# A chain of squares in contiguous tensors, other chunks for VectorE and GpSimd, and sums issued behind the next products

## The chip, the cores and the metric

One Trainium2 chip, all 8 cores. Each core runs the same program on 2 of the 16 batch elements; nothing is exchanged between them. A time is the device time of the slowest core, in microseconds. Lower is better.

## What is computed

Tokens come from a state-space kernel (256 rows of 256 positions for each batch element), 128 text rows are put behind them, and an attention layer and a mixture-of-experts layer follow. The change touches only the first part, of which the reference is:

```python
dtA = A * dt[:, None]
dA = (1.0 + dtA / 2) / (1.0 - dtA / 2)
C_term = C * B[None]
log_dA = jnp.log(dA)
V = jnp.exp(log_dA[:, :, None] * jnp.arange(L))       # powers 0..255 of dA
K = 2.0 * jnp.einsum('chn,hnl->chl', C_term, V).real
```

with H = 256 rows, N = 64 states, L = 256, and `C` taken from the input `x`. All of it is complex arithmetic in float32.

## The kernel before

The program has two blocks with a barrier of all engines between them. The first computes K, the second everything else. Inside a block each engine has its own stream, written by hand; semaphores order them.

**How K is tiled.** The 128 partitions hold 2 halves of 64 states, the free dimension 128 channels. The power 16a + w of dA is split: `VR`, `VI` hold the powers w = 0 to 15 for each channel (layout channel by power, so one power is every 16th element, a lane), `GR`, `GI` hold C_term times the powers 16a, for a = 0 to 15 and 2 batch elements. K is then a sum over the states, which TensorE does: for each channel one matmul with `ZR` against `GR` and one with `ZI` against `GI` (`ZR`, `ZI` are copies of V with the halves kept apart), both into `kps` in PSUM. TensorE's loop takes four channels at a time (L609 to L616).

**VectorE's stream.** First dt and dA (up to L391), then squares by repeated squaring: `power(n)` is lane n of VR and VI, for n = 2, 4, 8; then `steps_of`, the powers 16 to 128, already contiguous (L482 to L541). Between them lane 3, the lanes 5 to 7 and, at L542, the lanes 9 to 15 ("the products of nine": 7 x 128 = 896 elements an instruction). A complex product is `products` (four multiplications, L401) and `sums` (one subtraction, one addition, L408). `held_...` are copies in PSUM. Lane 0 is set to 1 and 0 by two memsets in VectorE's stream (L507, L508).

**G.** `own_times` (L472) is a wait, the products, a wait for them and the sums. It fills G for VectorE's own channels, `OWN` = 84 of 128: three levels over all 84 (a = 0, 1, 2 to 3), then, chunk by chunk of `DVE_CHUNKS`, a = 4 to 7 (8 elements a channel) and a = 8 to 15 (16 elements a channel). GpSimd does the same for the other 44 channels in two chunks, `POOL_CHUNKS`; it starts when VectorE has all steps (`at_steps`). `PE_CHUNKS` is the order in which TensorE takes the chunks; it waits for each (`at_own`, `at_pool`) before its first channel.

**The end of the block.** VectorE rounds and reduces some angles (`whole_turns`, `part_turns`, 1.55 us), then waits for `k_full`, all of TensorE's chunks, and transposes `kps` into `image` (L562). ScalarE meanwhile copies V into Z (`place`), splits weights, and takes a sine. Its stream is otherwise idle in two stretches: from 8 us, when it has the exponential, to the first `place` at 23.5, and from 43 to 57.8.

Of the kernel before, what the change touches and what calls it, by code (L numbers as in the profile page):

```python
# [11 lines left out]
P = 128  # L12
CORES = 8
BATCH, HID, NST = 16 // CORES, 256, 64
# [11 lines left out]
HALVES = HID // P  # L26
# [3 lines left out]
OWN = 84  # L30
DVE_CHUNKS = ((0, 24), (24, 36), (60, 24))
POOL_CHUNKS = ((84, 28), (112, 16))
# [3 lines left out]
    (1, "DVE", DVE_CHUNKS[1]),  # L36
    (2, "DVE", DVE_CHUNKS[2]),
    (1, "POOL", POOL_CHUNKS[1]),
# [121 lines left out]
def fusion_kernel(nc, ssm, c_ri, log_dt, txt, rby, qk_bias, rows, freq, w_up, w_down, w_small, ident_c, out):  # L160
# [4 lines left out]
    with ctx:  # L165
# [57 lines left out]
        at_root, at_steps, at_own, at_pool = [], [], [], []  # L223
        zeros_set, powers_placed = sem("zeros_set"), sem("powers_placed")
# [6 lines left out]
        with tok:  # L231
# [7 lines left out]
            quarter = sb("quarter", [P, 1], f32, tok)  # L239
            VR, VI = sb("VR", [P, P, POW], f32, tok), sb("VI", [P, P, POW], f32, tok)  # L240
# [50 lines left out]
            with nc.Block() as block:  # L291
# [15 lines left out]
                @block.scalar  # L307
                def _(act):
                    def place(lo, hi):

                        for z, v, sign in ((ZR, VR, 1.0), (ZI, VI, -1.0)):
                            for half in range(HALVES):
                                rows_h = slice(half * NST, (half + 1) * NST)
                                act.activation(z[rows_h, :, half, lo:hi], v[rows_h, :, lo:hi], ACT.Copy, scale=sign) \  # L314
                                    .then_inc(powers_placed, 1)

                    act.dma_start(par[NST:P, 0, :], log_dt[P:2 * P].partition_broadcast(NST)).then_inc(dt_in, 16)
                    act.dma_start(scal[:, 5:8], rby.partition_broadcast(P)).then_inc(scal_in, 16)
                    act.dma_start(qkb[:, :, :], qk_bias).then_inc(rby_in, 16)
                    act.dma_start(row_b[:, :, :].rearrange("p n d -> p (n d)"), rows.partition_broadcast(P)) \  # L320
                        .then_inc(rby_in, 16)
                    act.memzero(ZI[:, :, :, :].rearrange("p j h w -> p (j h w)")).then_inc(zeros_set, 1)
                    act.wait_ge(ssm_in, 16)
                    act.activation(par[:, 1, :], par[:, 1, :], ACT.Exp).then_inc(inv_exp, 1)
                    act.wait_ge(zeros_set, 2)
                    act.wait_ge(powers_low, 1)
                    place(0, POW // 2 + 1)
                    act.wait_ge(scal_ready, 1)
                    act.wait_ge(cst_in, 32)
                    act.activation(turns[:, :, 0, :], frq[:, :, :], ACT.Identity, scale=scal[:, C_FREQ:C_FREQ + 1])  # L330
                    act.activation(turns[:, :, 1, :], frq[:, :, :], ACT.Identity, scale=scal[:, C_FREQ:C_FREQ + 1],
                                   bias=quarter[:, :]).then_inc(angle, 1)
                    act.wait_ge(small_in, 16)
                    for n, factor in ((0, C_LOGIT), (3, C_OUT)):
                        part = ws_raw[:, n * WMAT:(n + 1) * WMAT]
                        act.activation(part, part, ACT.Identity, scale=scal[:, factor:factor + 1]) \
                            .then_inc(small_scaled, 1)
                    act.wait_ge(small_scaled, 2)
                    act.activation(ws_h[:, :], ws_raw, ACT.Copy).then_inc(hi_small, 1)


                    act.wait_ge(powers_whole, 1)
                    place(POW // 2 + 1, POW)

# [997 lines left out]
```

## Time and profile before

| | |
|---|---|
| three runs | 250.74, 263.75, 249.82 us; median 250.74 |
| profiled execution | 249.59 us; slowest core (5) has a span of 247.6 |
| spans of the 8 cores | 243.7 to 247.6 us |
| first block | 0 to 61.4 us: VectorE busy for 54, TensorE's 128 channels between 44.9 and 59.7 |
| second block | 61.4 to 247.6 us: TensorE over 90% busy |
| weights by DMA | queued by 6.6 us, all in before 31 |

The profile is one execution, taken on the slowest core. A timeline row is one instruction or several alike in a run (x8); it has start, busy time, engine, line, operation, output <- inputs, and in brackets the idle time before it and what ended it. "issue" stands for idle time in which the engine waited for nothing that the profile shows.

### The profile page before, as it was taken

How to read it: one execution, taken by the hardware profiler on the slowest of the kernel's cores; microseconds unless marked ns; L12 is line 12 of the kernel's file. 1: busy time of each engine (PE TensorE's matmuls, PEld its weight loads, DVE VectorE, ACT ScalarE, POOL GpSimd, SP SyncE). 2: the span in 40 equal slices, each digit the busy share in tenths (PEclk: the TensorE clock that was granted, in tenths of full speed). 3: DMA queues.
4: the chain of work that ended last, by engine and by line, in shares of the span. 5: the costliest groups of instructions: out<-in, count | busy, mean ns of one | idle time of the engine just before them, and what ended most of it. 6: DMA issues, size and time to landing. Idle time of an engine off the chain costs nothing.

```text
span 247.3 us, 4610 instructions; the slowest of 8 cores (243.7 to 247.6 us)
## 1 busy us (share of the span) xinstructions
PE 178.6 (72%) x1689; PEld 137.2 (55%) x1689; DVE 167.4 (68%) x427; ACT 131.2 (53%) x197; POOL 111.1 (45%) x132
## 2 busy tenths in 40 slices
PE   0000000435799998988999989896999999999993
PEld 0000000434595753433334534795998999999993
DVE  3999999996898899999986673418773622222221
ACT  5201989002549646665779597623447644444440
POOL 6000599910999426666620110026453464444441
PEclk9999999965799999999999999997999999999999
DMA  3999500000036072000000000044232051432101
GB/s 84 312 324 323 159 0 0 3 3 3 5 121 260 3 281 106 2 5 2 6 1 0 5 0 1 7 115 140 66 117 76 0 168 29 153 101 68 63 0 64
DMA packets 8181, 19.65 MB, mean 79 GB/s; under 512 B 1152, under 2 KB 4960, under 8 KB 7776
## 3 DMA queue, kind: packets, MB, share of 16 engines
q1 hardware_dynamic: 7648, 18.81, 23.4%
q10 hardware_dynamic: 512, 0.56, 0.6%
q8 instruction: 13, 0.21, 0.4%
q14 instruction: 8, 0.07, 0.1%
HBM read 13.72 MB, written 0.84 MB: 59 GB/s over the span
## 4 chain that ended last, share of the span: by engine, by line
PE 53%; DVE 9%; ACT 4%; DMA 4%; POOL 2%; issue 2%; ACTq 0%; DVEq 0%
PE ring L1166 9%; PE ring L1110 7%; PE ring L1111 7%; PE ring L1112 7%; PE av_ps L1183 5%; ACT probs L827 4%; PE side L1110 3%; PE side L1111 3%; PE side L1112 3%; DVE m_neg L988 3%; DMA gates<-gate_dram 2%; PE av_ps L1111 2%; PE av_ps L1112 2%; PE av_ps L1110 2%; DMA gate_dram<-gate_t 1%
## 5 line engine op out<-in xcount | busy, mean ns | idle before, releaser
L1057 POOL TENSOR_TENSOR act_l<-gated,act_h 128x384 fp32r<-128x384 f32 x36 | 36.9, 1028 | 55.2 <-ACT act_h L780 55.1
L876 DVE TENSOR_TENSOR gated<-gated,gates 128x384 f32<-128x384 f32 x32 | 19.0, 597 | 41.4 <-ACT gated L769 35.7
L988 DVE TENSOR_REDUCE m_neg<-ring 128x2 f32<-128x768 f32 x48 | 44.2, 951 | 3.5 <-PE ring L1166 2.4
L827 ACT ACTIVATE probs<-ring 128x768 f32<-128x768 f32 x48 | 37.9, 810 | 14.7 <-PE ring L1166 10.8
L614 PE MATMUL kps<-GR,ZR 128*32 128x32 f32 x256 | 7.3, 240 | 49.3 <-DVE GI L411 49.3
L1166 PE MATMUL ring<-QK 64*128 64x384 f32 x192 | 33.9, 408 | 4.3 <-ACT probs L827 2.8
L614 PEld LDWEIGHTS kps<-GR,ZR 128*32 128x32 f32 x256 | 6.8, 154 | 49.6 <-issue 44.8
L1110 PE MATMUL ring<-dn_h,act_h 128*128 128x256 f32 x108 | 31.0, 287 | 2.4 <-POOL act_l L1057 2.4
L1166 PEld LDWEIGHTS ring<-QK 64*128 64x128 f32 x192 | 16.3, 184 | 28.3 <-issue 12.1
L780 ACT ACTIVATE act_h<-gated 128x384 fp32r<-128x384 f32 x36 | 18.8, 523 | 24.8 <-DVE gated L876 23.6
L1111 PE MATMUL ring<-dn_l,act_h 128*128 128x256 f32 x108 | 30.8, 285 | 0.0
L1112 PE MATMUL ring<-dn_h,act_l 128*128 128x256 f32 x108 | 30.6, 283 | 0.0
L1110 PEld LDWEIGHTS ring<-dn_h,act_h 128*128 128x128 f32 x108 | 20.6, 191 | 2.8 <-ACT act_h L780 2.7
L1183 PE MATMUL av_ps<-probs,v_aug 128*32 128x384 f32 x192 | 20.5, 498 | 0.8 <-ACT probs L827 0.7
L1112 PEld LDWEIGHTS ring<-dn_h,act_l 128*128 128x128 f32 x108 | 20.8, 193 | 0.0
L1111 PEld LDWEIGHTS ring<-dn_l,act_h 128*128 128x128 f32 x108 | 20.7, 191 | 0.0
L215 POOL TENSOR_TENSOR dn_l<-dn_raw,dn_h 128x512 fp32r<-128x512 f32 x9 | 11.3, 1274 | 10.9 <-DVE m_split L998 10.9
L215 POOL TENSOR_TENSOR up_l<-up_raw,up_h 128x512 fp32r<-128x512 f32 x9 | 11.3, 1279 | 8.7 <-DVE m_split L998 8.7
L769 ACT ACTIVATE gated<-side 128x384 f32<-128x384 f32 x18 | 8.8, 491 | 11.0 <-PE side L1112 10.8
L314 ACT ACTIVATE ZR<-VR 64x1152 f32<-64x1152 f32 (+1 forms) x4 | 4.5, 1114 | 16.2 <-DVE mark L514 15.5
L769 ACT ACTIVATE gated<-av_ps 128x384 f32<-128x384 f32 x18 | 8.8, 491 | 7.3 <-PE av_ps L1112 7.2
L1110 PE MATMUL side<-hT_h,up_h 128*128 128x384 f32 x36 | 12.6, 350 | 0.1
(238 smaller groups left out, 454.4 us busy)
## 6 DMA issues: line engine op xcount, KB each, us to landing
gates<-gate_dram SPq DMA_DIRECT2D x16, 384.0 KB, 3.6
up_raw<-in_w_up SPq DMA_DIRECT2D x1, 2304.0 KB, 16.6
dn_raw<-in_w_down SPq DMA_DIRECT2D x1, 2304.0 KB, 23.0
QK<-qk_h SPq DMA_DIRECT2D x8, 192.0 KB, 2.4
QK<-qk_h SPq DMA_DIRECT2D x4, 384.0 KB, 2.7
QK<-qk_l SPq DMA_DIRECT2D x8, 192.0 KB, 2.4
ws_raw<-in_w_small SPq DMA_DIRECT2D x1, 1040.0 KB, 10.1
out<-h SPq DMA_DIRECT2D x2, 384.0 KB, 2.5
```

Of the source, the lines that this page charges most:

```text
L215: return eng.tensor_tensor(l, raw, h.bitcast(f32), ALU.subtract)
L769: act.activation(gated[:, u % 3, :], up_ps[u % 2][:, 0:TOK], ACT.Gelu).then_inc(gelu_done, 1)
L780: act.activation(act_h[:, u % 3, :], gated[:, u % 3, :], ACT.Copy).then_inc(hi_done, 1)
L827: read(act.activation(probs[:, r % NP], psum(what, n, b).rearrange("p (e n) -> p e n", e=2)[:, :, 0:TOK], ACT.Exp), what, n, b, 2)
L876: dve.tensor_tensor(gated[:, u % 3, :], gated[:, u % 3, :], gates[at % GATE_RING][:, q % 2, :], ALU.mult) \
L988: read(dve.tensor_reduce(m_neg[b][:, n // NT // PART, n % NT, :, n // NT % PART], psum(what, n, b).rearrange("p (e n) -> p e n", e=2)[:, : ...
L1057: pool.tensor_tensor(act_l[:, u % 3, :], gated[:, u % 3, :], act_h[:, u % 3, :].bitcast(f32), ALU.subtract).then_inc(lo_done, 1)
L1110: pe.matmul(to, a[0], w[0], start=first, stop=False, **more)
L1111: pe.matmul(to, a[0], w[1], start=False, stop=False, **more)
L1112: return pe.matmul(to, a[1], w[0], start=False, stop=last, **more)
L1166: ins = pe.matmul(psum(what, n, b)[:, e * BANK:e * BANK + TOK], left[rows_e], right[rows_e, p, :], start=True, stop=True)
L1183: ins = pe.matmul(av_ps[32 * j:32 * j + 32, 0:TOK], v_aug[b][:, i, 4 * g + j, :], probs[:, (r + j // 2) % NP, j % 2, :], start=i == 0, sto ...
```

## The change

The squares go into tensors of their own, `chain_r` and `chain_i`, [128, 4, 128], where each power is contiguous; ScalarE copies the lanes 1, 2, 4 and 8 from there into VR and VI (`lanes_set`), and VectorE waits for them before it uses them as a group. Lane 0 is set by GpSimd at its start. VectorE has 80 channels in chunks of 32, 28 and 20, GpSimd 48 in 28 and 20, and TensorE takes GpSimd's last chunk ahead of VectorE's. In the chunks, VectorE issues the next chunk's products between a product and its sums; since the cross products share their room, `products` takes the count that it must wait for (`read`) before it writes them.

```diff
-OWN = 84
-DVE_CHUNKS = ((0, 24), (24, 36), (60, 24))
-POOL_CHUNKS = ((84, 28), (112, 16))
+OWN = 80
+DVE_CHUNKS = ((0, 32), (32, 28), (60, 20))
+POOL_CHUNKS = ((80, 28), (108, 20))
...
     (1, "DVE", DVE_CHUNKS[1]),
+    (1, "POOL", POOL_CHUNKS[1]),
     (2, "DVE", DVE_CHUNKS[2]),
-    (1, "POOL", POOL_CHUNKS[1]),
...
+            chain_r, chain_i = (sb(name, [P, 4, P], f32, tok) for name in ("chain_r", "chain_i"))
...
-                    dve.tensor_tensor(VR[:, :, 1], num, rd, ALU.mult)
-                    step(dve.scalar_tensor_tensor(VI[:, :, 1], bh, 2.0, rd, ALU.mult, ALU.mult))
+                    dve.tensor_tensor(chain_r[:, 0], num, rd, ALU.mult)
+                    step(dve.scalar_tensor_tensor(chain_i[:, 0], bh, 2.0, rd, ALU.mult, ALU.mult))
+                    at_chain.append(count[0])
...
-                    def products(o, a, m, x, y):
+                    def products(o, a, m, x, y, read=2):
 
                         counted(dve.tensor_tensor(o[0], a[0], m[0], ALU.mult))
+                        after(read - 1)
                         counted(dve.tensor_tensor(x, a[1], m[1], ALU.mult))
                         counted(dve.tensor_tensor(o[1], a[0], m[1], ALU.mult))
+                        after(read)
                         return counted(dve.tensor_tensor(y, a[1], m[0], ALU.mult))
...
                     def power(n):
+                        return tuple(part[:, n.bit_length() - 1, :] for part in (chain_r, chain_i))
+
+                    def lane(n):
                         return tuple(part[:, :, n] for part in V)
...
                     third_factors()
                     after(third)
+                    dve.wait_ge(lanes_set, 4)
                     five = powers(V, 5, 8)
...
-                    dve.memset(VR[:, :, 0], 1.0)
-                    dve.memset(VI[:, :, 0], 0.0)
...
+                    dve.wait_ge(lanes_set, 8)
                     nine = powers(V, 9, POW)
...
-                    for first, size in DVE_CHUNKS:
-                        own_times(ahead(4, 8, first, size), ahead(0, 4, first, size),
-                                  own_steps(2, 4 * BATCH, first, size))
-                        own_times(ahead(8, 16, first, size), ahead(0, 8, first, size),
-                                  own_steps(3, 8 * BATCH, first, size))
-                        at_own.append(count[0])
...
+                    after(count[0])
+                    o, a, m = fourth(DVE_CHUNKS[0])
+                    crossed = products(o, a, m, *crossing(0, o))
+                    after(crossed)
+                    fours = sums(o, *crossing(0, o))
+                    for n, chunk in enumerate(DVE_CHUNKS):
+                        more = DVE_CHUNKS[n + 1:n + 2]
+                        for other in more:
+                            o, a, m = fourth(other)
+                            crossed = products(o, a, m, *crossing(0, o), fours)
+                        after(fours)
+                        o8, a8, m8 = eighth(chunk)
+                        eights = products(o8, a8, m8, *crossing(1, o8), at_own[-1] if n else fours)
+                        for other in more:
+                            after(crossed)
+                            fours = sums(o, *crossing(0, o))
+                        after(eights)
+                        at_own.append(sums(o8, *crossing(1, o8)))
...
+                    for n in range(4):
+                        act.wait_ge(dve_step, at_chain[n])
+                        for part, z in ((VR, chain_r), (VI, chain_i)):
+                            act.activation(part[:, :, 1 << n], z[:, n, :], ACT.Copy).then_inc(lanes_set, 1)
+                    act.wait_ge(zeros_set, 4)
+                    act.wait_ge(lanes_set, 8)
                     act.wait_ge(powers_low, 1)
                     place(0, POW // 2 + 1)
...
+                    pool.memset(VR[:, :, 0], 1.0).then_inc(zeros_set, 1)
+                    pool.memset(VI[:, :, 0], 0.0).then_inc(zeros_set, 1)
                     pool.memset(ZR[:, :, :, :], 0.0).then_inc(zeros_set, 1)
```

On VectorE, the first chunk of before, all of it (24 channels; 128x24x8 is a = 4 to 7, 128x24x16 is a = 8 to 15):

```order
L403 TENSOR_TENSOR GR<-GR,held 128x24x8 [waits dve_step]
L404 TENSOR_TENSOR cross<-GI,held 128x192
L405 TENSOR_TENSOR GI<-GR,held 128x24x8
L406 TENSOR_TENSOR cross<-GI,held 128x192
L410 TENSOR_TENSOR GR<-GR,cross 128x24x8 [waits dve_step]
L411 TENSOR_TENSOR GI<-GI,cross 128x24x8
L403 TENSOR_TENSOR GR<-GR,held 128x24x16 [waits dve_step]
L404 TENSOR_TENSOR cross<-GI,held 128x384
L405 TENSOR_TENSOR GI<-GR,held 128x24x16
L406 TENSOR_TENSOR cross<-GI,held 128x384
L410 TENSOR_TENSOR GR<-GR,cross 128x24x16 [waits dve_step]
L411 TENSOR_TENSOR GI<-GI,cross 128x24x16
```

and in the changed program the same place, from just behind the products of the first chunk's a = 4 to 7 (32 channels):

```order
L369 TENSOR_TENSOR GR<-GR,cross 128x32x8 [waits dve_step]
L370 TENSOR_TENSOR GI<-GI,cross 128x32x8
L360 TENSOR_TENSOR GR<-GR,held 128x28x8
L362 TENSOR_TENSOR cross<-GI,held 128x224 [waits dve_step]
L363 TENSOR_TENSOR GI<-GR,held 128x28x8
L365 TENSOR_TENSOR cross<-GI,held 128x224 [waits dve_step]
L360 TENSOR_TENSOR GR<-GR,held 128x32x16 [waits dve_step]
L362 TENSOR_TENSOR cross<-GI,held 128x512 [waits dve_step]
L363 TENSOR_TENSOR GI<-GR,held 128x32x16
L365 TENSOR_TENSOR cross<-GI,held 128x512 [waits dve_step]
L369 TENSOR_TENSOR GR<-GR,cross 128x28x8 [waits dve_step]
L370 TENSOR_TENSOR GI<-GI,cross 128x28x8
```

The second chunk's products and sums (28x8) now stand between the first chunk's products and its sums, and the second and fourth product each carry a wait.

On TensorE, the end of the block before (32x32 is one matmul's output block, x4 four channels) begins its last chunk so:

```order
L614 MATMUL kps<-GR,ZR 32x32 x4
L614 MATMUL kps<-GI,ZI 32x32 x4
L614 MATMUL kps<-GR,ZR 32x32 [waits pool_step]
L614 MATMUL kps<-GR,ZR 32x32 x3
L614 MATMUL kps<-GI,ZI 32x32 x4
L614 MATMUL kps<-GR,ZR 32x32 x4
```

and in the changed program so:

```order
L655 MATMUL kps<-GR,ZR 32x32 x4
L655 MATMUL kps<-GI,ZI 32x32 x4
L655 MATMUL kps<-GR,ZR 32x32 [waits dve_step]
L655 MATMUL kps<-GR,ZR 32x32 x3
L655 MATMUL kps<-GI,ZI 32x32 x4
L655 MATMUL kps<-GR,ZR 32x32 x4
```

The last chunk waits for VectorE and has five groups of four channels, where it waited for GpSimd and had four groups; the number of instructions from the start of the block to its end is the same.

## Rows read from the trace of the kernel before

**Rows 1.** VectorE's timeline, core 5; start us, us, engine line op out<-in [idle before].
```profile
59.76 1.31 DVE L562 STREAM_TRANSPOSE image<-kps 128x512 f32<-128x512 f32 x2 [2.00 <-PE kps L614]
```

**Rows 2.** TensorE's timeline, core 5, 44 to 60 us; same columns.
```profile
44.86 0.34 PE L614 MATMUL kps<-GR,ZR 128*32 128x32 f32 x8 [44.86 <-DVE GI L411]
...
47.52 0.34 PE L614 MATMUL kps<-GI,ZI 128*32 128x32 f32 x8
51.45 0.27 PE L614 MATMUL kps<-GR,ZR 128*32 128x32 f32 x8 [3.59 <-DVE GI L411]
...
53.19 0.31 PE L614 MATMUL kps<-GI,ZI 128*32 128x32 f32 x4
55.23 0.32 PE L614 MATMUL kps<-GI,ZI 128*32 128x32 f32 x4 [1.73 <-issue]
56.34 0.34 PE L614 MATMUL kps<-GR,ZR 128*32 128x32 f32 x8 [0.79 <-DVE GI L411]
...
57.96 0.31 PE L614 MATMUL kps<-GI,ZI 128*32 128x32 f32 x4
58.96 0.27 PE L614 MATMUL kps<-GI,ZI 128*32 128x32 f32 x2 [0.69 <-issue]
```

**Rows 3.** The page's groups: L614's matmuls and weight loads; busy, mean ns.
```profile
L614 PE MATMUL kps<-GR,ZR 128*32 128x32 f32 x256 | 7.3, 240 | 49.3 <-DVE GI L411 49.3
...
L614 PEld LDWEIGHTS kps<-GR,ZR 128*32 128x32 f32 x256 | 6.8, 154 | 49.6 <-issue 44.8
```

**Rows 4.** DMA view of 46:48, 52:54, 56:58, GB/s in 40 slices of 0.05 us.
```profile
GB/s 0 0 0 0 0 0 0 0 0 0 0 0 0 0 0 328 0 0 0 0 0 0 0 0 0 0 0 0 0 0 0 0 0 0 0 0 0 0 0 0
...
GB/s 0 0 0 0 0 0 0 0 0 0 0 0 0 328 0 0 0 0 0 0 0 0 0 0 0 0 0 0 0 0 0 0 0 0 0 0 0 0 0 0
...
GB/s 0 0 0 0 0 0 328 0 0 0 0 0 0 0 0 0 0 0 0 0 0 0 0 0 0 0 0 0 0 0 0 0 0 0 0 0 0 0 0 0
```

**Rows 5.** TensorE's timeline, core 3.
```profile
54.91 0.33 PE L614 MATMUL kps<-GI,ZI 128*32 128x32 f32 x4 [1.35 <-issue]
```

**Rows 6.** VectorE's timeline, core 5, the chain of squares.
```profile
14.12 0.37 DVE L415 TENSOR_TENSOR VR<-VR 128x128 f32<-128x128 f32 x1
14.41 0.36 DVE L416 TENSOR_TENSOR X<-VI 128x128 f32<-128x128 f32 x1
...
21.95 0.40 DVE L417 SCALAR_TENSOR_TENSOR step_i<-VR,VI 128x128 f32<-128x128 f32 x1
...
22.60 0.38 DVE L510 TENSOR_SCALAR kps<-VR 128x128 f32<-128x128 f32 x1
...
23.46 0.29 DVE L415 TENSOR_TENSOR step_r<-step_r 128x128 f32<-128x128 f32 x1
23.67 0.28 DVE L416 TENSOR_TENSOR X<-step_i 128x128 f32<-128x128 f32 x1
```

**Rows 7.** VectorE's timeline, core 5, the first chunk.
```profile
39.86 0.35 DVE L403 TENSOR_TENSOR GR<-GR,held 128x192 f32<-128x192 f32 x1
40.13 0.35 DVE L404 TENSOR_TENSOR cross<-GI,held 128x192 f32<-128x192 f32 x1
...
40.66 0.36 DVE L406 TENSOR_TENSOR cross<-GI,held 128x192 f32<-128x192 f32 x1
41.05 0.35 DVE L410 TENSOR_TENSOR GR<-GR,cross 128x192 f32<-128x192 f32 x1
...
41.70 0.55 DVE L403 TENSOR_TENSOR GR<-GR,held 128x384 f32<-128x384 f32 x1
42.17 0.56 DVE L404 TENSOR_TENSOR cross<-GI,held 128x384 f32<-128x384 f32 x1
...
44.16 0.55 DVE L411 TENSOR_TENSOR GI<-GI,cross 128x384 f32<-128x384 f32 x1
```

**Rows 8.** GpSimd's timeline, core 5, its second chunk.
```profile
44.10 0.40 POOL L578 TENSOR_TENSOR GR<-GR,step_r 128x128 f32<-128x128 f32 x1
...
49.50 0.73 POOL L585 TENSOR_TENSOR GI<-GI,Y 128x256 f32<-128x256 f32 x1
```

More of the change, by code:

```diff
@@ L305, in _ @@
                     sp.wait_ge(cst_in, 32)
[L307 to L343, printed above, removed]
-                    act.wait_ge(large_in, 32)
-                    act.activation(dn_flat[0], dn_raw, ACT.Copy)
-                    act.wait_ge(angle, 3)
-                    act.activation(pe_tab[:, :, :].rearrange("p i (f s) -> p i s f", s=2), turns[:, :, :, :], ACT.Sin,
-                                   scale=-TWO_PI)
@@ L485, in _ @@
                     z2 = square_difference(power(2), aside(0))
+                    at_chain.append(z2)
                     after(z2)
@@ L488, in _ @@
                     second_factors()
-                    third = products(power(3), power(1), power(2), aside(2), aside(3))
+                    third = products(lane(3), power(1), power(2), aside(2), aside(3))
                     after(crossed)
                     z4 = square_difference(power(4), aside(1))
+                    at_chain.append(z4)
                     after(third)
-                    third = sums(power(3), aside(2), aside(3))
+                    third = sums(lane(3), aside(2), aside(3))
                     after(z4)
@@ L502, in _ @@
                     z8 = square_difference(power(8), aside(0))
+                    at_chain.append(z8)
                     after(fifth)
@@ L550, in _, with fourth, eighth, crossing @@
                     own_times(ahead(2, 4, 0, OWN), ahead(0, 2, 0, OWN), own_steps(1, 2 * BATCH, 0, OWN))
[L551 to L556 removed]
+                    def fourth(chunk):
+                        return (ahead(4, 8, *chunk), ahead(0, 4, *chunk), own_steps(2, 4 * BATCH, *chunk))
+                    def eighth(chunk):
+                        return (ahead(8, 16, *chunk), ahead(0, 8, *chunk), own_steps(3, 8 * BATCH, *chunk))
+                    def crossing(of, o):
+                        at, width = ((0, BANK // 2), (BANK, BANK))[of]
+                        return tuple(room(cross[:, at + n * width:at + (n + 1) * width], o[0]) for n in range(2))
+                    after(count[0])
[16 more added lines that the diff above has]
+                        at_own.append(sums(o8, *crossing(1, o8)))
                     whole_turns()
```

41 lines of the change are left out of this document (39 added, 2 removed).

## The prediction

> **What bounds the kernel now.** I read the page first for the shape, then TensorE's timeline between 44 and 62 us, then the timelines of VectorE and GpSimd ahead of it. The change lies wholly in the first of the two blocks, which ends when VectorE transposes `kps` at 59.76 us after a wait on TensorE [rows 1]. What follows uses the result of those transposes and nothing that the change touches, so I take every microsecond that the transposes move as one that the end moves.
>
> TensorE's own timeline is where to look. A row of eight records is one side (ZR or ZI) of four channels, and rows stand 0.107 us apart in all three stretches, so a channel costs 0.053 us. The first 52 channels run without a break from 44.86 to 47.63. The next 36 start when VectorE's second chunk is ready at 51.45, but TensorE stops in the middle of the last row, at 53.19, and goes on at 55.23; the releaser is "issue", that is, nothing that the profile shows. The last 40 start with VectorE's last chunk at 56.34 and stop again in the middle of a row, at 57.96, until 58.96, again "issue" [rows 2]. The two stops are exactly 32 channels apart (channel 86.5 and channel 118.5). TensorE has 256 matmul records and 256 weight loads for each side of 128 channels, 8 instructions a channel [rows 3], so the stops are 256 instructions apart. The instruction queue's transfers stand beside them: one packet each in the slices at 46.75, 52.65 and 56.35, each 328 GB/s for 0.05 us, 16.4 KB, which is 256 instructions of 64 B [rows 4]. So TensorE runs out of instructions: one block ends at 22.5, 54.5, 86.5 and 118.5 channels.
>
> When is a block asked for? The packet at 52.65 is 1.1 us after the engine entered the block at 54.5 (its wait ended at 51.45), the one at 56.35 is 1.1 us after it entered the block at 86.5 (55.23). The missing instructions arrive 2.6 us after the packet both times. So entering a block starts the fetch of the next, and the next is there 3.73 us after (55.23 to 58.96). On core 3 the engine resumed at 54.91 instead of 55.23 [rows 5], so 3.4 us there. The packet at 46.75 belongs to the entry at 22.5; it was hidden by the wait for VectorE's second chunk. So the block bounds itself twice over: VectorE must deliver the second chunk, and then two fetches pass one behind the other before the last nine channels can run.
>
> **The change, part by part.** (1) Contiguous chain. A 128-element operation that reads one lane of VR/VI costs 0.29 us start to start (14.12 to 14.41), one on contiguous tensors 0.21 (23.46 to 23.67) [rows 6]. I count 21 operations between 12.5 and 23 us that lose the strided read: 19 of the chain and the two copies to `held_eighth`. 21 x 0.075 is 1.6 us. The two memsets leave VectorE: from L417 at 21.95 to the copy at 22.60 are 0.65 us [rows 6], against 0.28, so 0.37 more. Two exposed ends get shorter by 0.1 in all. Sum 2.05 us, by which everything from the products of nine on, and GpSimd's start, comes earlier. Its lower bound is 0.4 (the memsets alone, if the reads weren't what cost), its upper 2.4. ScalarE's eight lane copies run while ScalarE is otherwise waiting; the lanes 1 and 2 are needed some 3 us after VectorE has them, lanes 4 and 8 some 6 us after. No row has such a copy; at even 0.6 us each (the longest short ScalarE work I would allow) they stay hidden.
>
> (2) Fewer own channels. An operation costs 0.065 + n/960 us: 0.27 for 192 elements, 0.47 for 384 [rows 7]. Four channels less in the three common levels (8, 8 and 16 elements less, six operations each) give 0.2 us.
>
> (3) Sums behind products. A wait for the instruction just ahead costs 0.12 us (40.66 to 41.05 is 0.39 where 0.27 is due) [rows 7]; 12 such waits stand in the chunks now, 3 remain. But the first chunk is now 32 channels, and the next chunk's four products and two sums stand ahead of its last sums. It was 4.85 us from its first instruction to its last's end (39.86 to 44.71). Now: 6 operations of 256 elements (0.332 each), 6 of 512 (0.598), 6 of 224 (0.298), a wait and the tail, 7.59 us. It starts at 39.86 - 2.05 - 0.2 = 37.61 and **ends at 45.20, half a microsecond later than the 44.71 of now**. The second chunk follows at 49.8 (51.4 now), the last at 52.3 (56.3 now). VectorE itself thus gains 4 us.
>
> (4) GpSimd starts 2.05 earlier with four channels more, 1.4 us of work by its rows (6.1 us for 16 channels' last two levels, three quarters of the elements) [rows 8]; its second chunk is ready at 49.6 (50.2 now).
>
> (5) TensorE's order. The last piece is now VectorE's 20 channels, not 40 of two engines. Number and place of instructions stay, so blocks still end at 22.5, 54.5, 86.5 and 118.5. But the block that ends at 54.5 now lies in the stretch that runs freely: 60 channels are released at 45.2. Follow it on core 5: the entry at 22.5 comes with its packet 2.04 us after the first chunk's end (44.71 to 46.75), the instructions 2.6 later, so channel 54.5 waits until 45.20 + 4.64 = 49.84, though TensorE could be there at 48.3. Then 3.73 to channel 86.5 (53.57), 3.73 to channel 118.5 (57.30), and 0.80 from there to the transposes (58.96 to 59.76): **58.1 us, 1.65 earlier than now**. VectorE's second chunk (49.8), GpSimd's second (49.6, wanted at 53.6) and VectorE's last (52.3, wanted at 54.7) all lie in time. On cores with 3.4 us the same sum gives some 2.0 us less. I take 1.7.
>
> The sum goes against the profiled execution's own 249.6 us and gives 247.9. The runs shown have a median of 250.74, but one is 263.75; the other two have their middle at 250.3, and 250.3 - 1.7 = **248.6 us**.
>
> **The rivals.**
> A: the fetches do not hold TensorE, since most of them are hidden. Then channels 60 to 87 run from 49.8 to 51.3, GpSimd's 20 to 52.4, the last 20 to 53.8, the turns of VectorE end there too, and the transposes start at 53.8: 5.9 us less, 244.4. Against it stand two stops in one execution, with releaser "issue" [rows 2], and the same on other cores [rows 5]; for it only that 52 channels ran through once. The Trainium skill, Runtime: NRT & Kernel Launch, section Instruction fetch mechanics, says that the sequencer fetches the next block of 256 instructions while it executes the current one and that the cost of a crossing is mostly hidden. The rows have the block size but not the hiding (stops of 1.7 and 0.7 us); by that rule alone the time would be rival A's. 8 in 100.
> B: the block at 54.5 is already there when TensorE comes, so only two fetches chain. It enters at 48.2, goes on at 86.5 at 51.9, at 118.5 at 55.6; transposes at 56.4, 3.3 less, 247.0. For it: nothing in the rows shows a stop at 54.5. Against: the packet at 46.75 would then have no use. 12 in 100.
> C, the other side: the waits that the change puts ahead of the second and fourth product. They name instructions long finished, which cost nothing now where such a wait stands; but if each held VectorE until the instruction ahead had ended, it would cost 0.12. 18 of them stand ahead of the first chunk's end: 2.2 us, the end at 47.4, and three fetches later the transposes at 60.3, 0.5 after now: 250.8. It turns slower once the first chunk ends after 46.85, at 0.09 a wait. 7 in 100.
> D: the strided lanes were not what cost, so the chain gains 0.4 only: first chunk 46.85, transposes at 59.75, no change, 250.3. 5 in 100.
> The rest, 68 in 100, is the forecast, 247.9 to 249.3 by fetches of 3.4 or 3.73 us and half a microsecond in the sum.
>
> **Numbers.** Cores of one execution that leave the block together end up to 3 us apart (243.7 to 247.6 us spans), so the second block adds about 1 us of scatter. The range takes in B at the low end and C at the high: 246.6 to 250.6. A measurement of this kernel can tell 2%, 5 us. Faster by more than that is rival A and luck with B, 0.09; slower by more needs C and a second block that goes wrong, 0.02; within 2% 0.89.
>
> **What would show it.** Of the chain: 0.21 us start to start at L374 to L380 and the products of nine starting near 25.45. Of VectorE: its first chunk done at 45.2, its last at 52.3. Of the fetches: a new stop of TensorE some 1.5 us long at channel 54.5, a stop of 2 us at 86.5 and one of 2 us at 118.5, 3.4 to 3.7 us apart, all "issue", and transposes at 58.1 waiting for TensorE although VectorE's turns ended at 53.8. No stop at 54.5 means B; no stop at all A. I am wrong if TensorE's instructions per channel or the fetch's latency change, or if the first chunk's end moves by more than 0.5 us.

## The result, and the profile after

| | before | after |
|---|---|---|
| median on the same chip | 249.87 us (six runs) | 247.82 us, 247.57 to 248.46 (six runs) |
| ratio of the runs | | 0.9921, 95% interval 0.9899 to 0.9944 |
| profiled execution, slowest core's span | 249.59, 247.6 (core 5) | 247.57, 245.4 (core 2) |
| start of the transposes, by core | 59.16 to 59.77, mean 59.53 | 57.89 to 58.87, mean 58.15 |

The change gains 2.05 us, 0.8% (0.6 to 1.0). One run of before, 263.75 us, fell in a slower state that this program shows now and then, and is left out of the ratio; without it the median of before is 249.82 and the gain 2.00 us. The forecast was 248.6 us from a start of 250.3, a ratio of 0.9932; it lies in the interval.

The page of the kernel after, its span, the busy times and TensorE's two groups of the first block (the last bracket is the idle time before them and what ended it):

```profile
span 245.4 us, 4619 instructions; the slowest of 8 cores (242.3 to 245.4 us)
...
PE 178.8 (73%) x1689; PEld 137.0 (56%) x1689; DVE 164.1 (67%) x425; ACT 133.8 (55%) x205; POOL 113.1 (46%) x134
...
L655 PE MATMUL kps<-GR,ZR 128*32 128x32 f32 x256 | 7.6, 242 | 45.6 <-DVE GI L370 45.6
...
L655 PEld LDWEIGHTS kps<-GR,ZR 128*32 128x32 f32 x256 | 7.1, 156 | 45.6 <-issue 45.6
```

The number of instructions for the 128 channels is what it was [rows 3]. TensorE's timeline of core 2, 45 to 60 us, answers to [rows 2]; "issue" is a wait for nothing that the profile shows:

```profile
45.64 0.34 PE L655 MATMUL kps<-GR,ZR 128*32 128x32 f32 x8 [45.64 <-DVE GI L370]
...
48.51 0.34 PE L655 MATMUL kps<-GI,ZI 128*32 128x32 f32 x4
50.20 0.27 PE L655 MATMUL kps<-GI,ZI 128*32 128x32 f32 x2 [1.35 <-issue]
...
53.92 0.27 PE L655 MATMUL kps<-GI,ZI 128*32 128x32 f32 x2 [1.79 <-issue]
...
57.38 0.27 PE L655 MATMUL kps<-GI,ZI 128*32 128x32 f32 x2 [1.52 <-issue]
...
59.80 2.47 PE L1231 MATMUL av_ps<-ws_h 128*128 128x512 f32 x5 [1.67 <-PEq L292]
```

The whole first block of TensorE now hangs on its instructions. After the first chunk's wait ends at 45.64 it never waits for data again: three stops in the middle of a row, 3.72 and 3.46 us from one to the next, and no stop for VectorE's later chunks. The stop in the first stretch (48.51 to 50.20) is new; it stands inside the 32 + 28 channels that are released together, where the forecast put it. The instruction queue's packets stand beside the stops as they did before [rows 4]: one each at 47.55, 51.55 and 54.95 us on this core, and TensorE goes on 2.65, 2.37 and 2.43 us after them.

A word on counting. The program has two blocks; an instruction block is another thing, 256 instructions that are fetched together. A row of eight records stands for eight matmuls and their eight weight loads, so 16 rows make one instruction block, and the first stop stands behind row 27.5 (27 full rows and half a row), instruction 440. At 8 instructions a channel that is channel 55, and the next two are 87 and 119. The prediction calls them 54.5, 86.5 and 118.5; the half channel is 0.03 us and changes nothing in its sums.

VectorE's timeline of core 2, rows of the start, the chain, the products of nine, the chunks and the transposes [rows 1, 6, 7]:

```profile
4.33 0.42 DVE L321 TENSOR_SCALAR t<-par 128x128 f32<-128x128 f32 x1 [4.33 <-DMA par<-in_log_dt]
4.79 0.23 DVE L322 TENSOR_SCALAR t<-t 128x128 f32<-128x128 f32 x1
...
14.10 0.29 DVE L374 TENSOR_TENSOR chain_r<-chain_r 128x128 f32<-128x128 f32 x1
14.31 0.28 DVE L375 TENSOR_TENSOR X<-chain_i 128x128 f32<-128x128 f32 x1
...
25.75 1.07 DVE L360 TENSOR_TENSOR VR<-VR,kps 128x896 f32<-128x896 f32 x1
...
37.91 0.42 DVE L360 TENSOR_TENSOR GR<-GR,held 128x256 f32<-128x256 f32 x1
...
44.82 0.68 DVE L370 TENSOR_TENSOR GI<-GI,cross 128x512 f32<-128x512 f32 x1
...
49.46 0.61 DVE L370 TENSOR_TENSOR GI<-GI,cross 128x448 f32<-128x448 f32 x1
...
52.11 0.48 DVE L370 TENSOR_TENSOR GI<-GI,cross 128x320 f32<-128x320 f32 x1
...
53.10 0.96 DVE L431 SCALAR_TENSOR_TENSOR X<-X 128x768 f32<-128x768 f32 x1
58.18 1.31 DVE L551 STREAM_TRANSPOSE image<-kps 128x512 f32<-128x512 f32 x2 [4.12 <-PE kps L655]
```

The first chunk is ready at 45.50, the second at 50.07, the last at 52.59. VectorE has done all at 54.06 and waits 4.12 us for TensorE (2.00 before). A chain instruction takes 0.21 us start to start, as the contiguous ones did before [rows 6].

GpSimd's timeline of core 2, its first memsets and the last instruction of its second chunk [rows 8], and a lane copy in ScalarE's:

```profile
0.74 0.31 POOL L627 MEMSET VR<- 128x128 f32 x1 [0.29 <-POOLq L1376]
0.90 0.36 POOL L628 MEMSET VI<- 128x128 f32 x1
1.11 3.56 POOL L629 MEMSET ZR<- 128x4096 f32 x1
...
49.07 0.87 POOL L624 TENSOR_TENSOR GI<-GI,Y 128x320 f32<-128x320 f32 x1
```

```profile
14.10 0.42 ACT L575 ACTIVATE VR<-chain_r 128x128 f32<-128x128 f32 x1 [0.60 <-DVE chain_r L380]
```

### The profile page after: what moved, and what is told of

It reads as the page before. It is cut to its first block, busy times and chain, and to the rows that moved or that the text cites. A ratio compares the mean times of both kernels' runs of the same rounds, so it can differ in the third digit from the quotient of the medians.

```text
span 245.4 us, 4619 instructions; the slowest of 8 cores (242.3 to 245.4 us)
## 1 busy us (share of the span) xinstructions
PE 178.8 (73%) x1689; PEld 137.0 (56%) x1689; DVE 164.1 (67%) x425; ACT 133.8 (55%) x205; POOL 113.1 (46%) x134
## 4 chain that ended last, share of the span: by engine, by line
PE 50%; DVE 10%; ACT 5%; DMA 3%; POOL 3%; issue 3%; DVEq 0%; ACTq 0%
PE ring L1207 9%; PE ring L1151 7%; PE ring L1152 6%; PE ring L1153 6%; PE av_ps L1224 5%; ACT probs L868 4%; PE side L1151 3%; DVE m_neg L1029 3%; PE side L1152 3%; PE side L1153 3%; DMA gates<-gate_dram 2%; PE av_ps L1152 2%; PE av_ps L1153 2%; PE av_ps L1151 2%; DVE h L989 1%
## 5 line engine op out<-in xcount | busy, mean ns | idle before, releaser
L1098 POOL TENSOR_TENSOR act_l<-gated,act_h 128x384 fp32r<-128x384 f32 x36 | 37.0, 1030 | 53.8 <-ACT act_h L821 53.8
L917 DVE TENSOR_TENSOR gated<-gated,gates 128x384 f32<-128x384 f32 x32 | 19.7, 620 | 38.9 <-ACT gated L810 34.0
L1151 PE MATMUL av_ps<-hT_h,up_h 128*128 128x384 f32 x36 | 12.4, 344 | 0.0
L1152 PE MATMUL side<-hT_l,up_h 128*128 128x384 f32 x36 | 12.2, 339 | 0.0
```

Source lines behind the costliest of these rows:

```text
L917: dve.tensor_tensor(gated[:, u % 3, :], gated[:, u % 3, :], gates[at % GATE_RING][:, q % 2, :], ALU.mult) \
L1098: pool.tensor_tensor(act_l[:, u % 3, :], gated[:, u % 3, :], act_h[:, u % 3, :].bitcast(f32), ALU.subtract).then_inc(lo_done, 1)
L1151: pe.matmul(to, a[0], w[0], start=first, stop=False, **more)
L1152: pe.matmul(to, a[0], w[1], start=False, stop=False, **more)
```

## The experiments

The theory: the transposes come when TensorE has passed the first end of an instruction block (channel 55) and a row of fetches behind it, each asked for when TensorE enters the block before. So what counts is what lets TensorE pass the first ends early: in the kernel after VectorE's first chunk, in the kernel before its second. The rivals: that the data of the later chunks count (then the shorter VectorE stream is the gain), that the fetches are another engine's wait in disguise, and that the strided lanes were not the cost. Every comparison is made against the kernel before on the same chip (medians of 249.43 to 249.78 us). "Mean of the transposes" is over the 8 cores of one profiled execution; in most of these one to three cores got their `log_dt` late and run 0.2 to 0.9 us behind the others from the first instruction on, so means of different kernels can be compared to 0.1 or 0.2 us, not better.

### The two halves of the change apart

The contiguous chain alone (with ScalarE's lane copies and the two memsets of lane 0 on GpSimd), with the chunks, the order and the sums of before:

```diff
 (the kernel before)
+            chain_r, chain_i = (sb(name, [P, 4, P], f32, tok) for name in ("chain_r", "chain_i"))
...
+                    for n in range(4):
+                        act.wait_ge(dve_step, at_chain[n])
+                        for part, z in ((VR, chain_r), (VI, chain_i)):
+                            act.activation(part[:, :, 1 << n], z[:, n, :], ACT.Copy).then_inc(lanes_set, 1)
```

> The kernel before with the contiguous chain alone (ScalarE's lane copies, GpSimd's memsets), with the old chunks, 84 channels and the old order of products and sums. Theory: the first chunk is ready at 42.6 and the second at 49.3, 2.1 us earlier than before; two fetches follow the second chunk as before, so the transposes come at 57.7 and the time is 2.1 us below before, 247.8: all of the change's gain or a little more. Rival (each part brings its share of VectorE's 4 us, and the chain's half of them half of the gain): transposes near 58.8, time near 248.8.

The chunks, their order and the sums behind the products alone, with the strided chain:

```diff
 (the kernel before)
-OWN = 84
-DVE_CHUNKS = ((0, 24), (24, 36), (60, 24))
-POOL_CHUNKS = ((84, 28), (112, 16))
+OWN = 80
+DVE_CHUNKS = ((0, 32), (32, 28), (60, 20))
+POOL_CHUNKS = ((80, 28), (108, 20))
...
+                        eights = products(o8, a8, m8, *crossing(1, o8), at_own[-1] if n else fours)
```

> The kernel before with the other parts alone: 80 and 48 channels, the new chunks, the new order of TensorE, the sums behind the next products; the chain of squares stays strided. Theory: VectorE's first chunk is ready at 47.5 and three fetches are counted from it (4.65 + 2 x 3.73 + 0.8), transposes at 60.4, 0.7 later than before although VectorE's last chunk is ready 1.9 us earlier; time 250.4. Rival (VectorE's last chunk or TensorE's order sets the end): transposes 2 us or more earlier than before, time 248.

Measured: the chain alone 247.62 us, ratio 0.9917 (0.9900 to 0.9934), mean of the transposes 57.89; the chunks alone 249.86 us, 1.0013 (1.0000 to 1.0026), 59.84. TensorE's rows that begin after a wait, core 3, first of the chain alone, then of the chunks alone:

```profile
43.16 0.33 PE L630 MATMUL kps<-GR,ZR 128*32 128x32 f32 x8 [43.16 <-DVE GI L368]
...
49.76 0.27 PE L630 MATMUL kps<-GR,ZR 128*32 128x32 f32 x8 [3.60 <-DVE GI L368]
...
53.24 0.32 PE L630 MATMUL kps<-GI,ZI 128*32 128x32 f32 x4 [1.80 <-issue]
...
54.64 0.33 PE L630 MATMUL kps<-GR,ZR 128*32 128x32 f32 x8 [1.08 <-DVE GI L368]
```

```profile
47.34 0.34 PE L639 MATMUL kps<-GR,ZR 128*32 128x32 f32 x8 [47.34 <-DVE GI L413]
...
51.62 0.27 PE L639 MATMUL kps<-GI,ZI 128*32 128x32 f32 x2 [1.07 <-issue]
...
55.34 0.27 PE L639 MATMUL kps<-GI,ZI 128*32 128x32 f32 x2 [1.79 <-issue]
...
58.80 0.27 PE L639 MATMUL kps<-GI,ZI 128*32 128x32 f32 x2 [1.52 <-issue]
```

The chain carries the whole gain; both kernels came within 0.6 us of what was expected of them. The chunks alone make VectorE done earlier and TensorE's first channel 2.5 us later (47.34 against 44.86 on core 5 of before), and three fetches in a row eat all that the later chunks gained. What follows: the contiguous chain is worth its microseconds wherever the chunks lie (1.64 us at the transposes with the old chunks, 59.53 to 57.89, and 1.69 with the new, 59.84 to 58.15; rival D falls), and the rest of the change is worth nothing. How much of it is the strided reads and how much the memsets that left VectorE was not run apart; the rows have 0.21 us for 0.29 at each operation of the chain.

### Another chunk first

GpSimd's first chunk is ready at 42.67 in the kernel after, 2.8 us ahead of VectorE's, and stood second.

```diff
 PE_CHUNKS = (
-    (0, "DVE", DVE_CHUNKS[0]),
     (0, "POOL", POOL_CHUNKS[0]),
+    (0, "DVE", DVE_CHUNKS[0]),
```

> The changed kernel with TensorE taking GpSimd's first chunk (28 channels, ready at 42.7 us) ahead of VectorE's first (32, ready at 45.5); nothing else. Theory (three fetches one behind the other, the first asked for when TensorE passes channel 22.5): the first is asked for 2.8 us earlier, channel 54.5 finds its instructions at 47.3, VectorE's second chunk (50.1) sets when 86.5 is passed, about 51.1, and one fetch of 3.73 us follows: transposes at 55.6 instead of 58.2, time about 2.6 us below the changed kernel, 245.3. Rival (TensorE's own work or VectorE's last chunk sets the end): the same 60 channels wait for the same two chunks, so nothing moves, 247.8.

Measured: 247.34 us, 0.9909 (0.9879 to 0.9939), with the transposes at 55.4 to 56.2 (mean 55.74), 2.4 us earlier than in the kernel after and where the theory had them. The time did not follow: 245.3 was expected, and the ratio moved by 0.3 us only. In this execution seven cores had spans of 240.0 to 243.1 us and core 2 had 246.2. The windows of core 2, the columns being busy time and number of instructions by engine, then TensorE's granted clock, the DMA share and GB/s:

```profile
60.00:64.00 4.00, 2.25 (x10) 1.53 (x8) 3.20 (x7) 0.99 (x2) 3.85 (x6) 0.50 0.01 2
64.00:68.00 4.00, 4.00 (x13) 3.44 (x12) 3.29 (x12) 0.70 (x3) 3.92 (x5) 0.50 0.00 0
```

and the first of them on core 5:

```profile
60.00:64.00 4.00, 2.85 (x11) 2.03 (x10) 3.02 (x6) 0.84 (x3) 3.94 (x4) 0.50 0.01 2
```

Core 1 has 1.00 in both windows and a span of 240.2 us. But core 5, with 0.50 and then 0.67 (and 0.50 already from 57 us on), has 240.8, and core 0, with the same two numbers, 242.6. So the lower clock there is not by itself what made core 2 reach 246.2. The same program was run again:

> The kernel of e1_pool_first once more, beside the two above on one chip: its transposes came at 55.4 to 56.2 as the theory said, but the slowest core gained only 0.5 us over the changed kernel. Theory: the mean over the cores keeps the 2 us or more (244.3 to 242.3 in the first look), and the slowest core loses it where TensorE starts the second block at its lower clock; time 246.5 to 247.3. Rival: the slowest core of the first look was an accident; time 245.3.

Measured: 245.71 us, 0.9859 (0.9829 to 0.9889), transposes 55.4 to 56.0, mean 55.69. That is the rival's side (245.3) and outside the 246.5 to 247.3 of the theory with the clock: what held the slowest core in the first four runs came back in one of six (247.25), on another chip, and its cause stays open. The two intervals overlap; the step in the first block is the same in both, 2.4 us. Whether the kernel before gains by the same edit tells if it is the order itself or the first end of an instruction block that it moves:

```diff
 (the kernel before)
 PE_CHUNKS = (
-    (0, "DVE", DVE_CHUNKS[0]),
     (0, "POOL", POOL_CHUNKS[0]),
+    (0, "DVE", DVE_CHUNKS[0]),
```

> The kernel before with GpSimd's first chunk ahead of VectorE's first on TensorE, nothing else. Theory: in the kernel before, the fetches are counted from VectorE's second chunk, since channel 54.5 lies in it; the order of the first two changes nothing, transposes at 59.2 to 59.8 as before, ratio 1.00. Rival (taking GpSimd's chunk first is worth something by itself): about 1 us less or more.

Measured: 249.22 us, 0.9993 (0.9978 to 1.0008), mean of the transposes 59.64 against 59.53. TensorE, core 3:

```profile
44.12 0.34 PE L614 MATMUL kps<-GR,ZR 128*32 128x32 f32 x8 [44.12 <-POOL GI L585]
...
51.43 0.33 PE L614 MATMUL kps<-GR,ZR 128*32 128x32 f32 x8 [4.31 <-DVE GI L411]
...
54.75 0.32 PE L614 MATMUL kps<-GI,ZI 128*32 128x32 f32 x4 [1.18 <-issue]
```

There GpSimd's chunk is hardly earlier than VectorE's (TensorE starts at 44.12, against 44.83 on core 3 of before), and channel 55 waits for VectorE's second chunk anyway (51.43, against 51.42), so nothing moves. The order pays only where it brings forward an end of an instruction block.

### The ends of the blocks moved

184 instructions that do nothing, put ahead of TensorE's first channel, so that the instruction blocks end 23 channels earlier:

```diff
+                    for _ in range(184):
+                        pe.nop("pad")
                     pe.wait_ge(powers_placed, 4 * HALVES)
```

> The changed kernel with 184 instructions that do nothing in front of TensorE's first matmul, so that a block of 256 instructions ends just there and the next ones at channels 32, 64 and 96. They run in the first microseconds. Theory: the block with the first matmul is entered long before VectorE's first chunk, so the fetch behind it is done; two fetches are left, for 64 and 96, asked for at about 46.9 and 50.6, and 32 channels follow the last: stops at channels 64 and 96, none at 32, transposes near 56.3, time 1.9 us below the changed kernel, 245.9, with more instructions. If the wait of the first matmul stands ahead of the block's end, three fetches remain and the transposes come near 58.5. Rival (the stops are no instruction fetch): they stay at channels 54.5, 86.5 and 118.5, and nothing moves.

Measured: 249.20 us, 0.9981 (0.9967 to 0.9994). The first forecast, two fetches, no stop at channel 32 and 245.9 us, missed: there are three stops, which is the case of the first wait standing ahead of the block's end, with transposes near 58.5. TensorE, core 3:

```profile
45.64 0.34 PE L657 MATMUL kps<-GR,ZR 128*32 128x32 f32 x8 [45.64 <-DVE GI L370]
...
49.03 0.34 PE L657 MATMUL kps<-GR,ZR 128*32 128x32 f32 x8 [1.45 <-POOL Y L620]
...
52.76 0.33 PE L657 MATMUL kps<-GR,ZR 128*32 128x32 f32 x8 [1.79 <-issue]
...
56.21 0.33 PE L657 MATMUL kps<-GR,ZR 128*32 128x32 f32 x8 [1.52 <-issue]
...
59.97 2.47 PE L1233 MATMUL av_ps<-ws_h 128*128 128x512 f32 x5 [1.82 <-PEq L292]
```

184 instructions are 11.5 rows of 16. The first stop, in the middle of the 28th row in the kernel after, now stands behind the 16th, which is channel 32, and the next two each 16 rows on, with the same data, the same matmuls and the same times between them. The instruction queue's packets moved too. Here is the first, GB/s in 40 slices of 0.05 us: in the kernel after (core 2, from 46.5 us on), and in this one (core 3, from 45 us on):

```profile
GB/s 0 0 0 0 0 0 0 0 0 0 0 0 0 0 0 0 0 0 0 0 0 328 0 0 0 0 0 0 0 0 0 0 0 0 0 0 0 0 0 0
```

```profile
GB/s 0 0 0 0 0 0 0 0 0 0 0 0 0 0 0 0 0 0 0 0 0 0 0 0 0 0 0 0 0 0 0 328 0 0 0 0 0 0 0 0
```

It comes at 46.55 us where it came at 47.55, and the others at 50.00, 53.75 and 57.25; TensorE goes on 2.5 to 2.8 us after each. The first one's releaser is named as GpSimd, whose Y nothing of TensorE waits for: the profile's name for a wait that it doesn't see. **The stops follow the count of instructions, not the data, and a packet of instructions goes ahead of each.** That settles what they are. The transposes came at 58.38 in the mean, 0.23 later than in the kernel after, and the first matmul of the second block 0.50 later (60.27 against 59.78), since an instruction block now ends there too: it comes 3.75, 4.03 or 4.31 us after the stop at channel 96 ends, by the core, where in the kernel after it comes 1.62 us after the transposes start, on every core. The ratio is 0.6% above that of the kernel after, 1.5 us; the other 1.0 is in the second block and was not taken apart.

### No sums behind products

The kernel after with `own_times` in the chunks again, each product followed by its own sums (the two waits inside `products`, which cost nothing, go too):

```diff
-                    for n, chunk in enumerate(DVE_CHUNKS):
-                        more = DVE_CHUNKS[n + 1:n + 2]
...
+                    for first, size in DVE_CHUNKS:
+                        own_times(ahead(4, 8, first, size), ahead(0, 4, first, size),
+                                  own_steps(2, 4 * BATCH, first, size))
+                        own_times(ahead(8, 16, first, size), ahead(0, 8, first, size),
+                                  own_steps(3, 8 * BATCH, first, size))
+                        at_own.append(count[0])
```

> The changed kernel with one part undone: in the chunks, each product is followed by its own sums again (the chain, the 80 channels, the chunks and TensorE's order stay). Theory (the fetches are counted from the end of VectorE's first chunk): that chunk takes 6.05 us instead of 7.59 and ends at 43.95 instead of 45.50, the transposes come 1.5 us earlier, at 56.7, though VectorE's last chunk ends 1.1 us later (53.7). Time 246.3. Rival (the overlap saves VectorE's waits and so time): transposes 1.1 us later than the changed kernel's, time 248.9.

Measured: 246.39 us, 0.9879 (0.9857 to 0.9902), mean of the transposes 56.73. TensorE, core 3:

```profile
44.13 0.33 PE L630 MATMUL kps<-GR,ZR 128*32 128x32 f32 x8 [44.13 <-DVE GI L368]
...
48.41 0.27 PE L630 MATMUL kps<-GI,ZI 128*32 128x32 f32 x2 [1.08 <-issue]
49.53 0.33 PE L630 MATMUL kps<-GR,ZR 128*32 128x32 f32 x8 [0.59 <-DVE GI L368]
...
51.86 0.27 PE L630 MATMUL kps<-GI,ZI 128*32 128x32 f32 x2 [0.63 <-issue]
...
53.82 0.34 PE L630 MATMUL kps<-GR,ZR 128*32 128x32 f32 x8 [0.57 <-DVE GI L368]
...
55.59 0.27 PE L630 MATMUL kps<-GI,ZI 128*32 128x32 f32 x2 [0.91 <-issue]
```

VectorE's last chunk is ready 1.2 us later than in the kernel after (53.8 against 52.6), and the transposes still start 1.4 us earlier, because the first chunk is 1.5 us earlier. TensorE passes channel 55 at 48.41, and the stops at 87 and 119 end 3.45 and 3.73 us later each (51.86 and 55.59), although the rows show it waiting for VectorE in between (49.53, 53.82): those waits are hidden in the fetches. That is the clearest case of the theory: a slower VectorE stream, a faster kernel. Both edits together:

> The kernel of e5_no_overlap with GpSimd's first chunk first on TensorE. Theory: the first fetch is asked for at the end of GpSimd's chunk (42.7), channel 54.5 is passed at 47.3, VectorE's second chunk is ready at 49.5, channel 86.5 is passed near 50.5, one fetch later (54.2) the rest runs: transposes at 55.0, 0.6 earlier than with GpSimd first alone. Time 245.5 to 246.5, as the second block's scatter has it. If the scatter alone decides, no better than e1_pool_first.

Measured: 245.13 us, 0.9832 (0.9810 to 0.9854), mean of the transposes 55.47. The rows of core 1, TensorE's and VectorE's:

```profile
42.78 0.34 PE L630 MATMUL kps<-GR,ZR 128*32 128x32 f32 x8 [42.78 <-POOL GI L599]
...
53.81 0.33 PE L630 MATMUL kps<-GR,ZR 128*32 128x32 f32 x8 [1.50 <-DVE GI L368]
```

```profile
54.26 0.96 DVE L429 SCALAR_TENSOR_TENSOR X<-X 128x768 f32<-128x768 f32 x1
55.17 1.31 DVE L526 STREAM_TRANSPOSE image<-kps 128x512 f32<-128x512 f32 x2
```

The transposes have no wait in front of them, on this core and on five others: the fetches are no longer the bound there, VectorE's own stream is. It ends at 55.2, which, with three cores late from their start, is why the transposes came at 55.47 and not at the expected 55.0.

### What GpSimd's memsets cost

In the kernel after, VectorE's first instruction ends at 4.75 on seven of eight cores, whatever its start (3.34 to 4.33), a moment after GpSimd's memset of ZR (1.11 + 3.56 = 4.67). In the kernel before it ended at 4.33 and that memset at 4.25 (core 5). The two memsets of lane 0 behind the first work of GpSimd instead of ahead of it:

```diff
-                    pool.memset(VR[:, :, 0], 1.0).then_inc(zeros_set, 1)
-                    pool.memset(VI[:, :, 0], 0.0).then_inc(zeros_set, 1)
                     pool.memset(ZR[:, :, :, :], 0.0).then_inc(zeros_set, 1)
...
                     pool.tensor_tensor(t[:, 0, 4:5], t[:, 0, 3:4], minus_half[:, 0:1], ALU.pow).then_inc(root_done, 1)
+                    pool.memset(VR[:, :, 0], 1.0).then_inc(zeros_set, 1)
+                    pool.memset(VI[:, :, 0], 0.0).then_inc(zeros_set, 1)
```

> The changed kernel with the two memsets of lane 0 moved behind GpSimd's `pow` and the memset of ZR, so that the memset of ZR starts and ends 0.37 to 0.42 us earlier (ends at 4.25 as in the kernel before, 4.67 in the changed one). Theory S: VectorE's first instruction (TENSOR_SCALAR t<-par) cannot end before that memset does, so it ends at 4.33 instead of 4.75, VectorE's whole stream of the first block comes 0.4 us earlier (first chunk's last instruction ends near 45.1 instead of 45.50), and the transposes of core 2 start at 57.8 instead of 58.2, 57.75 in the mean over cores instead of 58.15. Time 247.4. Rival T: VectorE's start is set by the transfer of log_dt that it also waits for, so nothing moves: first instruction ends at 4.75, transposes at 58.15 in the mean, time 247.8.

Measured: 247.96 us, 0.9926 (0.9907 to 0.9945). GpSimd's and VectorE's timelines, core 2:

```profile
0.74 3.51 POOL L627 MEMSET ZR<- 128x4096 f32 x1 [0.29 <-POOLq L1376]
```

```profile
3.55 0.78 DVE L321 TENSOR_SCALAR t<-par 128x128 f32<-128x128 f32 x1 [3.55 <-DMA par<-in_log_dt]
4.36 0.23 DVE L322 TENSOR_SCALAR t<-t 128x128 f32<-128x128 f32 x1
```

The instruction started 0.8 us earlier than in the kernel after, lasted 0.78 us where its neighbour of the same shape takes 0.23, and ended at 4.33: it follows the memset, not the transfer. VectorE's first chunk came 0.42 earlier (45.22 for TensorE's first row against 45.64). The transposes did not follow in full: 58.09 in the mean against 58.15, or 57.85 against 58.05 on the cores whose `log_dt` came in time (six and seven), 0.2 where 0.4 was expected; a fetch took 4.0 us on some cores (53.22 to 57.22 on core 0), more than any in the kernel after. The time shows nothing of it: 247.96, where 247.4 was expected and 247.8 if nothing moved. The same edit on the best version so far:

> The changed kernel with every product followed by its own sums, GpSimd's first chunk first in TensorE's order, and the two memsets of lane 0 behind GpSimd's `pow`. Against the same kernel without the last edit (245.13 us, transposes 55.1 to 55.7): theory S (the memset of ZR sets VectorE's start) gives VectorE's stream 0.4 us earlier. TensorE starts at GpSimd's first chunk, which starts from VectorE's steps, so it too moves 0.4: transposes at 54.7 to 55.3, time 244.7. Rival T: no change, 245.1.

Measured: 245.57 us, 0.9823 (0.9801 to 0.9844), the transposes at 54.71 to 55.19, mean 54.92 against 55.47 without it (55.36 on the five cores without a late `log_dt`; none was late here). So the 0.4 us arrives at the transposes. In time (244.7 was expected) it is the same as that version. So the best version is the change without the overlap and with GpSimd's chunk first, with or without the late memsets: some 1.7% faster than the kernel before, 0.9% faster than the kernel after.

| kernel | TensorE starts, core 3 | mean of the transposes | ratio to before |
|---|---|---|---|
| chunks alone | 47.34 | 59.84 | 1.0013 |
| before, GpSimd first | 44.12 | 59.64 | 0.9993 |
| after | 45.64 | 58.15 | 0.9921 |
| chain alone | 43.16 | 57.89 | 0.9917 |
| after, no overlap | 44.13 | 56.73 | 0.9879 |
| after, GpSimd first (second run) | 43.34 | 55.69 | 0.9859 |
| both | 43.37 | 55.47 | 0.9832 |
| both, late memsets | 42.41 | 54.92 | 0.9823 |

The first column does not order the table. The chain alone starts TensorE 1.0 us earlier than the kernel without overlap (43.16 against 44.13) and has its transposes 1.2 us later, since its first two pieces end at channel 52 and channel 55 waits for VectorE's second chunk. What orders the fetch-bound kernels is when TensorE passes channel 55: on core 3 it resumes there at 51.62 (chunks alone), 50.19 (after) and 48.41 (no overlap), and the transposes start 7.97, 7.98 and 7.98 us later; in the chain alone the second chunk starts at 49.76, and they start 7.74 us later. That is two fetches and some 0.8 us.

Over the table the ratio falls with the transposes: 4.92 us from the first line to the last against 1.9% of 249.6, 4.7 us. The prediction's premise that the end moves as the transposes do holds on the whole, and not for steps below a microsecond.

## Why the prediction was right, and where not

- **The bound.** "So TensorE runs out of instructions": shown by the 184 idle instructions, which moved the stops to channels 32, 64 and 96, and the packets with them. The stops are at channels 55, 87 and 119 without them, not at 54.5, 86.5 and 118.5.
- **(1) The chain.** Forecast 2.05 us from dA to the products of nine. Core 5 of before has 15.59 us from L390 to that instruction (11.90 to 27.49), core 2 of after 13.42 (12.33 to 25.75): 2.17. Right, mis-sized by 0.12; ScalarE's lane copies took 0.42 us and stayed hidden.
- **What failed in that step:** "The two memsets leave VectorE" counted them as gone. They went ahead of GpSimd's memset of ZR, moved its end from 4.25 to 4.67, and VectorE's first instruction with it: 0.42 us back. The late-memsets kernel shows it. They should have been priced on the queue that they moved to.
- **(2), (3) VectorE.** The first chunk was to start at 37.61 and last 7.59; it started at 37.91 (the 0.42 less the 0.12) and lasted 7.59 to 45.50. Forecast 45.20, off by 0.3 for that one reason. Second chunk 50.07 (49.8), last 52.59 (52.3), turns 54.06 (53.8): the same 0.3 throughout. Waits ahead of the second and fourth product cost nothing (0.30 us start to start for 224 elements), so rival C falls.
- **(4) GpSimd** 49.94 (49.6), again 0.3.
- **(5) The fetches.** Forecast for core 5, with its latency of 3.73: 49.84, 53.57, 57.30, transposes 58.1. With the start as measured (45.50) the same sum gives 50.14, 53.87, 57.60 and 58.40; core 2 had 50.20, 53.92, 57.38 and 58.18. The third step was 3.46, the short latency. So **58.1 was hit by two small errors that cancel**, 0.3 of start and 0.27 of latency. The new stop at 54.5, three stops in all, and transposes that wait for TensorE though VectorE is done were all there: rivals A and B fall, and with A the cost of a crossing that is mostly hidden: the three crossings here left TensorE idle for 1.35, 1.79 and 1.52 us.
- **The time.** The mean of the transposes moved by 1.38 us, less than the 1.7 of the forecast, since cores of before with 3.4 us fetches were already earlier than core 5 (core 3 at 59.16), and one core of after got its `log_dt` late (58.87; without it the step is 1.48). The prediction's "some 2.0 us less" for such cores set them against core 5's 59.76. The median moved by 2.05, so the 1.7 came out near it by luck as well. The 0.7 between 1.38 and 2.05 lies behind the transposes, in a block that the change doesn't touch. It is not the granted clock: that was 0.978 in the mean of the 8 cores before and 0.995 after in the profiled executions, but 0.987 over the six runs of after and 0.986 over the 19 runs of before that were made with the first experiments (perhaps on another chip). The mean span of the cores falls by 1.6 us between the same runs (245.9 to 244.3), that of the slowest core by 1.7 (247.4 to 245.7). What makes up the rest stays open.

So the sign and the mechanism were right and the size came out by errors that cancel, and the forecast did not draw from its own sum that a part of the change works against the rest: (3) makes the first chunk half a microsecond later than before, and with three fetches behind it nothing else that (3) gains can arrive. Of the 2.7 us by which the first chunk grew (4.85 to 7.59), some 1.5 are the overlap and the other 1.2 its eight more channels. The experiment without the overlap gave 1.4 us at the transposes.

## What to carry to other kernels

Where an engine stops with nothing to wait for, count its instructions between the stops; if the count is the same each time, it runs out of instructions, and what counts is when it enters a block. So the pieces of work that lie ahead of the first ends of blocks should come early, even if the last one gets later. Early is not the same as small: a small first piece gains nothing if the first end lies in the next one, as in the chain alone. Overlap that lengthens the piece with the first end in it is a loss there, however much it shortens the stream. Other sizes of the first chunk with the rest kept were not run. And an instruction moved off a busy engine is not gone: price it on the queue it joins, and on whatever shares a resource with that queue.

## What the runs showed of the hardware that was not expected

- An instruction fetch of TensorE took 3.45 or 3.73 us from one stop's end to the next, and now and then 4.00: steps of 0.27 us, varying from fetch to fetch on one core. What makes the steps was not tried.
- A `TENSOR_SCALAR` of VectorE (128x128, float32) and a memset of GpSimd do not end independently: VectorE's took 0.42 to 1.42 us on seven cores of the kernel after, always ending 0.08 or 0.09 us after the memset, where its neighbours take 0.23; on the eighth it started at 4.98, after the memset's end, and took 0.23. The Trainium skill, SBUF — State Buffer, section Who interferes with whom, says that `tensor_scalar` can enter a mode in which it shares a port pair with GpSimd, and that whoever comes first holds the pair for the whole instruction while the other blocks. The trace agrees: the VectorE instruction never ended before the memset that had started first. That it was in this mode no row says.
- TensorE's granted clock after the transposes differs from core to core of one execution, at about the same work: in the first run with GpSimd's chunk first, 0.50 (1.2 GHz) on core 2 and 1.00 (2.4 GHz) on core 1 between 60 and 68 us. Core 2's was 1.00 to 58 us, while TensorE ran K's matmuls and then had little to do for 2 us, fell in the next microsecond (0.75), and rose between 68 and 72 (0.91) after 4 us without a gap. Core 5 had 0.50 from 57 us to 64 and 0.67 in the 4 us after them, and its span was 0.6 us above core 1's (240.8 against 240.2); so the 246.2 of core 2 is not explained by it.
